# Routed experts in tiles of 128 rows in place of 256

## The edit

Two constants that follow from one: a tile has 128 rows, `SUB` falls from 2 to 1, `NT` rises from 71 to 135.

```diff
@@ -42,7 +42,7 @@
 PRB = 8
 SCB = 3
 
-E_SLOTS = 256
+E_SLOTS = 128
 SUB = E_SLOTS // P
 
 CAP = TOKENS + E_SLOTS
```

## The program it belongs to

```python
def _L1_ffn_ref(x, ...):
    ...
    topw, topi = jax.lax.top_k(probs, K)          # K = 2
    topw = topw / jnp.sum(topw, axis=-1, keepdims=True)
    gates = jnp.zeros((T, E), xf.dtype).at[jnp.arange(T)[:, None], topi].set(topw)

    def expert(ls, lb, W1, B1, W2, B2):
        h = jax.nn.gelu(_ln(xf, ls, lb) @ W1.T + B1, approximate=False)
        return h @ W2.T + B2
    ys = jax.vmap(expert)(expert_ln_scale, expert_ln_bias, w1, b1, w2, b2)
    out = jnp.einsum('te,etd->td', gates, ys)
```

## Where the time went without the edit

| | |
|---|---|
| median of 3 runs | 1231.83 us (1229.07 to 1232.3) |
| the profiled execution | 1232.46 us |
| its span | 1230.5 us |
| PE busy in the span | 965.8 us (78%) |
| PE busy from 930 to 1130 us | 200.00 us of 200.00, granted clock 1.00, 157 GB/s |
| PE busy from 1190 to 1231 us | 0.00 us (the results are read back and added) |
| `We` | 71 transfers of 322.0 KB, 2.6 us to landing |
| `GX` | 71 transfers of 130.0 KB, 2.1 us to landing |
| gelu, 128x256 | 284 of 473 ns |
| scatter of results | 142 of 983 ns |

### Profiler output for the unedited kernel

How to read it: one execution, slowest core, us unless ns; L and a number is a source line. 1 busy time by engine, 2 the same in 40 slices (tenths; PEclk the granted TensorE clock), 3 DMA queues, 4 the chain that set the end, 5 groups by cost and what they waited for, 6 DMA issues and landing times. The chain is left out here.

```text
span 1230.5 us, 26134 instructions
## 1 busy us (share of the span) xinstructions
PE 965.8 (78%) x7916; PEld 637.3 (52%) x7916; DVE 775.1 (63%) x2147; ACT 611.1 (50%) x1231; POOL 633.6 (51%) x1161
## 2 busy tenths in 40 slices
PE   1399999999999999357787777775109999999960
PEld 0134444444444443146665655654109999999960
DVE  4178888888888884235898888996503333333326
ACT  1138888888888878224434434342104444444420
POOL 7665565565566200023377777777523555555540
PEclk9999999999999999758987887897559999999985
DMA  6212222222222200043122111201134444444429
GB/s 173 80 53 56 55 56 67 75 75 56 55 56 65 77 25 2 16 121 104 35 59 64 49 56 47 61 32 34 35 88 159 154 160 163 156 153 160 166 92 367
DMA packets 102203, 109.39 MB, mean 89 GB/s; under 512 B 18542, under 2 KB 84188, under 8 KB 102018
## 3 DMA queue, kind: packets, MB, share of 16 engines
q1 hardware_dynamic: 93442, 90.92, 24.5%
q0 software_dynamic: 8640, 16.93, 4.4%
HBM read 35.94 MB, written 23.10 MB: 48 GB/s over the span
## 5 line engine op out<-in xcount | busy, mean ns | idle before, releaser
L509 DVE TENSOR_REDUCE attn_NM<-attn_smax 128x2 f32<-128x512 f32 x512 | 327.2, 685 | 59.1 <-PE attn_smax L598 56.5
L446 ACT ACTIVATE attn_PR<-attn_score 128x512 f32<-128x512 f32 x512 | 289.4, 600 | 60.0 <-PE attn_score L614 54.0
L1646 POOL DMA_INDIRECT results<-moe_YS,moe_IT x142 | 139.5, 983 | 150.2 <-DVE moe_IT L1664 126.1
L1698 ACT ACTIVATE moe_HG<-moe_xph,moe_We 128x256 f32<-128x256 f32 x284 | 121.5, 473 | 181.5 <-PE moe_xph L1720 181.5
L598 PE MATMUL attn_smax<-attn_KP,attn_QP 64*128 64x256 bf16 x1024 | 180.4, 283 | 1.7 <-DVE attn_NM L509 1.7
L614 PE MATMUL attn_score<-attn_QP,attn_KP 64*128 64x256 bf16 x1024 | 174.2, 274 | 9.0 <-DVE attn_NM L509 8.0
L646 PE MATMUL attn_pv<-attn_PR,attn_V 128*32 128x256 f32 x2048 | 163.0, 391 | 2.1 <-ACT attn_PVS L454 1.8
L1029 POOL DMA_INDIRECT sorted_rows<-mix_ZX,mix_SI x128 | 127.8, 998 | 52.6 <-issue 34.0
L1730 PEld LDWEIGHTS moe_xpy<-attn_W2T,moe_HG 128*128 128x128 f32 x1136 | 137.9, 192 | 3.6
L1671 DVE TENSOR_TENSOR moe_YB<-moe_xpy,moe_We 128x256 f32<-128x256 f32 x71 | 30.2, 425 | 172.2 <-PE moe_xpy L1730 172.2
L1730 PE MATMUL moe_xpy<-attn_W2T,moe_HG 128*128 x1136 | 138.1, 275 | 0.0
(11 more groups left out here) (238 smaller groups left out, 1652.2 us busy)
## 6 DMA issues: line engine op xcount, KB each, us to landing
moe_We<-attn_WX SPq DMA_DIRECT2D x71, 322.0 KB, 2.6
attn_QP<-attn_S SPq DMA_DIRECT2D x96, 128.0 KB
attn_KP<-attn_S SPq DMA_DIRECT2D x96, 128.0 KB
moe_GX<-sorted_rows SPq DMA_DIRECT2D x71, 130.0 KB, 2.1
moe_Y<-results SPq DMA_DIRECT2D x16, 512.0 KB, 7.5
mix_W1e<-in_L_ffn_W SPq DMA_DIRECT2D x32, 128.0 KB
mix_W2e<-in_L_ffn_W SPq DMA_DIRECT2D x32, 128.0 KB
attn_w_raw<-in_L_ffn_w SPq DMA_DIRECT2D x16, 256.0 KB, 3.7
```

Of the source, the lines that this page charges most:

```text
L446: nc.scalar.activation(PR[:, n % PRB, :], SC[n % SCB][:, :], ACT.Exp).then_inc(exp_out, 1)
L509: nc.vector.tensor_reduce(NM[:, k % NMB, :, h ^ 1], PM[n % SCB][:, :].rearrange("p (t m) -> p t m", t=TPB), AX.X, ALU.max, negate=True).th ...
L1646: nc.gpsimd.indirect_dma_start(out=results, out_offset=bass.IndirectOffsetOnAxis(ap=IT[:, j % OUTS, n:n + 1], axis=0), in_=YS[:, j % OUTS, ...
L1698: nc.scalar.activation(HG[:, j % 2, n, :], PH[n][:, :], ACT.Gelu, bias=We[:, j % TURN, H + n:H + n + 1])\
```

## Forecast, written ahead of the run

The prediction took SyncE's queue to set the pace in the routed experts: 135 passes of 2.65 us, 358 us, 93 us more than 265. All else stays: 1231.8 + 93 is 1325 us; it predicted 1326 us, between 1305 and 1355.

## Measured

New time over old: 1.093, so slower.

The kernel with tiles of 128 rows took 1344.03 us (median of 4 runs, 1343.79 to 1348.31), the kernel before 1230.45 us beside it. The ratio is 1.093, 95% interval [1.0901, 1.096]: slower by about 114 us. The profiled executions have spans of 1342.4 and 1230.5 us, a difference of 111.9 us.

What follows compares the result with a forecast made beforehand.

Steps and rivals of the forecast that it cites:

- the pass of the queue replaces TensorE as what sets the pace: Routed experts, loading of tiles: SyncE's pass of about 2.65 us, hidden behind 3.73 us before, now exceeds TensorE's 1.87 us.
- a pass of 2.65 us, so 93 us more: SyncE's queue in the routed experts: 135 passes of 2.65 us are 358 us, 93 us more than 265.
- TensorE idles about 0.8 us per tile and may be granted less clock: Routed experts: TensorE idles about 0.8 us per tile; at half clock a tile takes about 3.7 us, costing some more.
- traffic is no limit: Loading of the routed experts' tiles: about 450 KB per 2.65 us is 170 GB/s, near the 157 GB/s of before.
- TensorE alone would gain 13 us from less padding: Routed experts: TensorE alone would need 252 us for 135 tiles instead of 265 us for 71, gaining 13 us.
- The other side of the prediction: SyncE's queue gets through a pass in under 1.87 us, TensorE sets the pace, kernel ends at 1219 us; faster 0.04.

## Afterwards

### Why the prediction was right, and where it was off

**The main cause.** A tile is loaded by one pass of SyncE's queue: two register reads, two issues. The pass takes about 2.8 us whatever the tile holds. With 256 rows TensorE needed 3.73 us per tile, and the pass hid behind it; with 128 rows TensorE needs 1.9 us, and the pass sets the pace, 135 times. Shown by leaving the register reads out, with the work on their registers, and keeping every transfer: at 128 rows a pass that waits for nothing went from about 2.7 to 1.13 to 1.30 us and the kernel from 1344.0 to 1248.2 us, 96 of the 114 us; at 256 rows the same edit gave 3 us (1226.2 against 1229.1 us). With eight buffers in place of five as well, the kernel of 128 rows took 1216.2 us.

**Step: the pass of the queue replaces TensorE as what sets the pace.** Right. It was forecast from two numbers of the kernel before: passes 2.65 us apart where nothing is waited for, and 1.0 us of waiting in 3.73. After, 134 passes took 382.3 us, and the queue waited for no buffer.

**Step: a pass of 2.65 us, so 93 us more.** The mechanism was right, the size too small. The passes averaged 2.85 us, and that term came to 124.6 us; 27 of the 31.6 us between are this length, 134 times 0.20 us. The first four passes after the change are still 2.66 to 2.74 us apart. From the sixth on the usual one takes 2.76 us: those passes also carry the two semaphore waits that the first five don't have. In the trace the stretch where they stand, between the last register work and the first issue, is 0.06 us longer, though both are satisfied. The rest is irregular: 22 issues of the weights took over 0.6 us, up to 1.67, in place of 0.50. During 21 of these 22 a packet of the instruction queue q8, described below, was moving. The 2.7 us read from the waits of the steady part was the better estimate, and it was set aside for the figure of a quiet start. Against this, 9.2 us came back behind the last pass and 3.5 us ahead of the first, which left 112 us. Neither was foreseen: together they hide 12.7 of the 31.6 us, which is luck, and the forecast of 1326 us ends only 18 us short of 1344.

**Step: TensorE idles about 0.8 us per tile and may be granted less clock.** The idling came, the lower clock did not. From 930 to 1130 us TensorE was busy 148.4 of 200 us, so idle 0.74 us per pass, and the granted clock was 1.00, the 2.4 GHz level.

**Step: traffic is no limit.** Right for bandwidth: 162 GB/s after, and the kernel of 128 rows without reads and with eight buffers moved 244 GB/s with TensorE never idle. Too simple in one point: with half the bytes of the weights copied and the reads kept, the kernel took 1314.7 us, 29 us less, of which 22.9 us lay in shorter passes, mainly in the register read of the first row (median 0.66 to 0.52 us). So copying more also lengthens the queue's own instructions.

**Step: TensorE alone would gain 13 us from less padding.** Right, a little too large: without the reads the kernel took 1216.2 us at 128 rows, with eight buffers, against 1226.2 us at 256 with five, neither held up by the loading. From its first transpose to its last product TensorE took 261.2 us in place of 268.9. The other side of the prediction (1219 us if the pass took under 1.87 us) thus had about the right time for its condition, but needed one more condition that was not seen. With the reads gone and five buffers kept the kernel took 1248.2 us, not 1219: a few copies take 3.3 to 4.0 us, and five buffers are too short a lead for them at 1.9 us a tile. At 3.73 us a tile the same five buffers gave twice the lead.

**What makes a copy late** no experiment shows, as no run took the suspect away; the trace of the kernel without reads and with five buffers ties the two closely. Halving the bytes of the copies there hardly changed the time (1244.6 us). Three of its late copies were issued at 1000.77, 1013.91 and 1026.69 us, and a packet of the instruction queue q8 (16,384 bytes) began within half a microsecond of each. The row of q8 in the views of the DMA from 1001.0 to 1001.5, from 1014.0 to 1014.5 and from 1027.0 to 1027.5 us (queue, kind: packets, MB, share of 16 engines):

```profile
q8 instruction: 1, 0.02, 18.6%
```
```profile
q8 instruction: 1, 0.02, 12.3%
```
```profile
q8 instruction: 1, 0.02, 11.6%
```

One packet at 18.6% of 16 engines for 0.5 us is 1.5 us on one engine, and 0.9 to 1.0 us at the other two. A copy that shares that engine and is complete only when all its parts are there would be late by about as much, and so it was: of the completions recorded for the rows and weights of the tile at 1000.77 us, 29 were in by 1003.25 us and the last two came at 1004.13 and 1004.78 us, 1.5 us behind. Over the whole stage, 24 of the 135 copies took over 3.2 us from issue to landing, and during 23 of them such a packet was moving. Each of the 22 packets overlapped such a copy, and the copies that overlapped none took 2.48 us in the median. The Trainium skill, in "Runtime: NRT & Kernel Launch", section "Instruction fetch mechanics", says that the engines' instructions are refilled in 16 KiB blocks while the program runs, and calls the cost of going on to the next block "mostly hidden". The trace agrees with the refill (packets of about 0.02 MB, one per six tiles); whether it stays hidden depended on the buffers: with five, late copies held TensorE up; with eight the kernel took 32 us less, although 43 copies took over 3.2 us, 37 of them while such a packet moved, and TensorE waited for none from 930 to 1130 us.

### What to carry to other kernels

Before making tiles smaller, count what a tile costs however small it is: here one pass of the issuing queue, which can be read as the distance between the first issues, while all buffers are free, and checked in the steady part as the tile's time less the queue's wait per pass. Take the larger of the two; the steady one includes the waits and the traffic. If that is above the new time per tile, the queue sets the pace, and the number of buffers matters as well, since their lead in microseconds shrinks with the tile.

### What the runs showed of the hardware

- Two register reads of one word in a row, both from tables in SBUF, differ: the first took 0.27 us (0.263 to 0.347), the second 0.66 us in the median, and only 0.28 us in the very first pass, before any copy had been issued. With half the bytes under way it took 0.52 us. That the copies lengthen it is shown by that run alone; why the first read keeps its 0.27 us beside the same copies stays open. The Trainium skill, in "DMA: Bandwidth & Descriptors", section "Latency and other measured facts", gives such a load a floor of about 600 ns. The trace differs, with 0.27 us for the first read of every pass.
- A transfer of 322 KB could be issued on one queue every 1.87 us along with 65 KB of rows and a scatter, at 244 GB/s and 73% of the DMA engines, from 930 to 1130 us without TensorE ever waiting, once eight were allowed under way or in use.
- The 16 KB packets of q8 come in a rhythm of tiles, not of time: 22 of them in 135 tiles of 128 rows, one per six, whether a tile took 1.9 us or 2.8 us. What they went with differed. Without the reads, at 1.9 us a tile in most passes, they went with late copies (24 of 322 KB over 3.2 us, 21 of 161 KB). With both reads, at 2.85 us a tile, only 5 copies took over 3.2 us, and the packets went with 21 of the 22 issues of the weights over 0.6 us.
